# Experts' outputs added to their tokens' rows by accumulating indirect DMAs

## What was changed

The scattered row becomes four words longer: token number, both probabilities and the first expert are carried along, so that each slot row knows its token. A DRAM sum of 1024 rows (and 128 more for padding rows) is seeded with `xres`. ScalarE scales a tile's result by the row's probability as it copies it out, and GpSimd adds it to the sum with an indirect DMA that accumulates; each waits for the one before. At the end one DMA from DRAM to DRAM copies the sum to the output. The last block with its gathers is gone. The four words are also part of the filling written during the attention layer, in 23 transfers in place of 16.

```diff
@@ -96,8 +96,9 @@
         sb0, _, sem0 = pool(whole)
         xres = sb0("xres", [P, NT, D])
         ident = sb0("ident", [P, P])
-        xs_d = nc.dram_tensor("slot_rows_scratch", (NS * P, D), F32).ap()
-        ys_d = nc.dram_tensor("slot_out_scratch", (NS * P, D), F32).ap()
+        W = D + 4
+        xs_d = nc.dram_tensor("slot_rows_scratch", (NS * P, W), F32).ap()
+        acc_d = nc.dram_tensor("out_sum_scratch", (TOK + P, D), F32).ap()
         z_ok, xs_zero = sem0("zeros_ready"), sem0("slot_rows_zeroed")
         ident0, ident_ok = sem0("ident_zeroed"), sem0("ident_ready")
 
...
@@ -199,7 +200,7 @@
             bias = {n: sb(n, [P, KD]) for n in ("bq", "bk", "bv")}
             bqs = sb("bq_scaled", [P, KD])
             bo = sb("bo_rows", [P, D])
-            zeros = sb("zeros", [P, D])
+            zeros = sb("zeros", [P, W])
             bankT = ps("bankT", [P, KC, P])
             bankJ = [ps(f"bankJ{i}", [P, CK]) for i in range(2)]
             bankS = [ps(f"bankS{i}", [P, CK]) for i in range(2)]
...
@@ -324,6 +325,10 @@
                                 pl.dma_start(bias[n][:, :], a["L0_xattn_" + n].rearrange("(k p) -> p k", p=P)).then_inc(b_in, 16)
                         pl.dma_start(bo[:, :], a["L0_xattn_bo"].partition_broadcast(P)).then_inc(b_in, 16)
                         pl.memset(zeros[:, :], 0.0).then_inc(z_ok, 1)
+                        pl.wait_ge(z_ok, 1)
+
+                        pl.iota(zeros[:, D:D + 1], pattern=[[0, 1]], base=TOK, channel_multiplier=1,
+                                allow_small_or_imprecise_dtypes=True).then_inc(z_ok, 1)
 
                     @block.tensor
                     def _(pe):
...
@@ -473,19 +477,18 @@
                 def _(sp):
                     def zero_rows(i):
 
-                        sp.dma_start(xs_d[ds(i * ZR, ZR), :].rearrange("(s p) d -> p s d", s=2),
-                                     zeros[0:ZR // 2, :].unsqueeze(1).to_broadcast([ZR // 2, 2, D])
-                                     ).then_inc(xs_zero, 16)
-                    sp.wait_ge(z_ok, 1)
+                        sp.dma_start(xs_d[ds(i * P, P), :], zeros[:, :]).then_inc(xs_zero, 16)
+                    sp.wait_ge(z_ok, 2)
+                    sp.dma_start(acc_d[TOK:TOK + P, :], zeros[:, 0:D]).then_inc(xs_zero, 16)
                     with sp.Fori(0, NT - 2) as t:
                         for b in range(2):
                             sp.wait_ge(t_mm, KD * (2 * t + b + 3))
                             sp.dma_start(ctxs[:, b, :, :], ctx_d[ds(2 * t + b + 4, 1)].rearrange(
                                 "g (k p) d -> p (g k) d", p=P)).then_inc(ctx_in[b], 16)
                             zero_rows(2 * t + b)
-                    for i in range(2 * (NT - 2), B):
+                    for i in range(2 * (NT - 2), NS):
                         zero_rows(i)
-                    sp.wait_ge(xs_zero, 16 * B)
+                    sp.wait_ge(xs_zero, 16 * (NS + 1))
 
                 @block.gpsimd
                 def _(pl):
...
@@ -1176,7 +1179,7 @@
         fetch = sb0("next_expert_wanted", [P, NS], I32)
         with ExitStack() as st:
             sb, ps, sem = pool(st)
-            xrow = sb("xn_rows", [P, NT, D])
+            xrow = sb("xn_rows", [P, NT, W])
             rw = sb("router_wT", [P, KD, E])
             rb = sb("router_b", [P, E])
             V_, W_, O_ = range(3)
...
@@ -1237,6 +1240,10 @@
             later, nexts = sb("expert_is_later", [P, NS, E]), sb("next_expert_minus_E", [P, NS])
             some = sb("next_expert_exists", [P, NS])
             tab_ok = sem("slot_tables_ready")
+            tab = sb("slot_row_facts", [P, NS, 4])
+            slot_p, slot_id = sb("slot_prob", [P, NS]), sb("slot_token", [P, NS], I32)
+            id_ok, tab_in, row_ok = sem("token_ids_ready"), sem("slot_row_facts_in"), sem("slot_row_tables_ready")
+            acc_in, row_chain = sem("out_sum_seeded"), sem("slot_row_chain")
             io_ok, bf_ok = sem("iota_ready"), sem("rows_before_ready")
             one_ok = sem("ones_ready")
             sel_ok, r_mm = sem("choices_ready"), sem("ranks_done")
...
@@ -1254,13 +1261,16 @@
                     for v, base, step in ((iE, -E, 1), (iJ, 0, P), (iS, 0, 1)):
                         pl.iota(v[:, :], pattern=[[step, v.shape[1]]], base=base, channel_multiplier=0,
                                 allow_small_or_imprecise_dtypes=True).then_inc(io_ok, 1)
+                    pl.iota(xrow[:, :, D:D + 1].rearrange("p t o -> p (t o)"), pattern=[[P, NT]], base=0,
+                            channel_multiplier=1, allow_small_or_imprecise_dtypes=True).then_inc(id_ok, 1)
                     pl.memset(ones[:, :], 1.0).then_inc(one_ok, 1)
                     pl.wait_ge(one_ok, 1)
 
                     pl.affine_select(out=before[:, :], in_=ones[:, :], compare_op=ALU.is_gt, fill=0.0,
                                      base=0, pattern=[[1, P]], channel_multiplier=-1).then_inc(bf_ok, 1)
 
-                    pl.wait_ge(xs_zero, 16)
+                    pl.wait_ge(xs_zero, 16 * (NS + 1))
+                    pl.wait_ge(id_ok, 1)
                     pl.wait_ge(pos_ok, 2)
                     for k in range(2):
                         for t in range(NT):
...
@@ -1314,6 +1324,8 @@
                     c.link(dve.tensor_scalar(den[:, :], e2[:, :], 1.0, None, ALU.add))
                     c.link(dve.reciprocal(prob2[:, 0, :], den[:, :]))
                     tt(prob2[:, 1, :], prob2[:, 0, :], e2[:, :], ALU.mult)
+                    for col, v in ((1, prob2[:, 0, :]), (2, prob2[:, 1, :]), (3, i1[:, :])):
+                        c.link(dve.tensor_copy(xrow[:, :, D + col:D + col + 1].rearrange("p t o -> p (t o)"), v))
 
                     dve.wait_ge(r_mm, 2)
                     c.link(dve.tensor_copy(cnt[:, :], bankC[:, 0:E]))
...
@@ -1418,7 +1431,7 @@
                     def rows(s, b):
                         sp.wait_ge(x_tr, s + 1)
                         plain(sp)
-                        sp.dma_start(xs[:, b, :], xs_d[ds(s * P, P), :]).then_inc(x_in2[b], 16)
+                        sp.dma_start(xs[:, b, :], xs_d[ds(s * P, P), 0:D]).then_inc(x_in2[b], 16)
 
                     def step(s, b, rows_of_next=True):
 
...
@@ -1443,6 +1456,8 @@
                     sp.wait_ge(sc_done, 16 * 2 * NT)
                     rows(0, 0)
                     rows(1, 1)
+                    sp.dma_start(tab[:, :, :], xs_d[:, D:W].rearrange("(s p) c -> p s c", p=P)).then_inc(tab_in, 16)
+                    sp.dma_start(acc_d[0:TOK, :].rearrange("(t p) d -> p t d", p=P), xres[:, :, :]).then_inc(acc_in, 16)
                     step(1, 1)
                     pairs = (last - 3) // 2
                     with sp.Fori(0, pairs) as i:
...
@@ -1450,18 +1465,30 @@
                             step(2 * i + 2 + h, h)
                     for s in range(2 + 2 * pairs, last):
                         step(s, s % 2)
+                    sp.wait_ge(o_st[last % 2], 16 * (last // 2 + 1))
+                    sp.dma_start(out_d.rearrange("(p t) d -> p (t d)", p=P),
+                                 acc_d[0:TOK, :].rearrange("(p t) d -> p (t d)", p=P)).then_inc(done, 16)
+                    sp.wait_ge(done, 16)
 
                 @block.gpsimd
                 def _(pl):
                     route_pool(pl)
 
+                    pl.wait_ge(row_ok, 2)
+                    pl.wait_ge(acc_in, 16)
+
                     def step(s, b):
+
+                        if not (isinstance(s, int) and s == 0):
+                            pl.wait_ge(o_st[1 - b], 8 * (s + b))
+                        pl.tensor_copy(now_id[:, b:b + 1], slot_id[:, ds(s, 1)]).then_inc(now_ok, 1)
+                        pl.wait_ge(now_ok, s + 1)
                         pl.wait_ge(o_cp, 1 + s + 1)
                         plain(pl)
-                        pl.dma_start(ys_d[ds(s * P, P), :], osb[:, b, :]).then_inc(o_st[b], 16)
-                    tiles(pl, 0, step)
-                    pl.wait_ge(o_st[0], 16 * ((NS + 1) // 2))
-                    pl.wait_ge(o_st[1], 16 * (NS // 2))
+                        pl.indirect_dma_start(acc_d, bass.IndirectOffsetOnAxis(ap=now_id[:, b:b + 1], axis=0),
+                                              osb[:, b, :], None, compute_op=ALU.add).then_inc(o_st[b], 16)
+                    step(0, 0)
+                    tiles(pl, 1, step)
 
                 @block.tensor
                 def _(pe):
...
@@ -1545,7 +1572,9 @@
                         act.wait_ge(used, PCS + out_piece(s) + 1)
                         if stored:
                             act.wait_ge(o_st[b], (s - b) * 8)
-                        act.activation(osb[:, b, :], bankO[:, :], ACT.Copy).then_inc(o_cp, 1)
+                        if isinstance(s, int) and s == 0:
+                            act.wait_ge(row_ok, 2)
+                        act.activation(osb[:, b, :], bankO[:, :], ACT.Copy, scale=slot_p[:, ds(s, 1)]).then_inc(o_cp, 1)
 
                     def y_high(s):
```

(51 more changed lines are left out.)

## What the kernel has to compute

```python
def _L0_ffn_ref(x, router_w, router_b, W, V, W_out):
    ...
    router_logits = x_flat @ router_w.T + router_b
    top_vals, top_ids = jax.lax.top_k(router_logits, TOP_K)
    top_probs = jax.nn.softmax(top_vals, axis=-1)
    ...
    for e in range(N_EXPERTS):
        tok, slot = jnp.nonzero(top_ids == e, size=CAPACITY, fill_value=(N, 0))
        w = probs_pad[tok, slot][:, None]
        xin = x_pad[tok]
        a = xin @ W[e]
        b = xin @ V[e]
        y = a * (b * jax.nn.sigmoid(b)) @ W_out[e]
        out = out.at[tok].add(y * w)
    return out[:N].reshape(Bq, Tq, D)
...
x = x + _L0_ffn_ref(_layernorm(x, axis=-1), L0_ffn_router_w, L0_ffn_router_b, L0_ffn_W, L0_ffn_V, L0_ffn_W_out)
```

## The kernel as it stood

| | |
|---|---|
| median of 3 runs | 1923.55 us (1922.89 to 1924.87) |
| the profiled execution: own time, span | 1925.69 us, 1923.8 us |
| busy share of the span: TensorE, VectorE, ScalarE, GpSimd | 87%, 72%, 56%, 27% |
| scatters to the slot rows: first issued, last issued | 1435.33 us, 1454.62 us |
| rows of tiles 0 and 1 requested from | 1457.44 us |
| rows of tiles 0, 1, 2 turned by TensorE at | 1460.25, 1478.01, 1495.25 us |
| one tile in the middle of the loop | 17.8 us |
| last matmul ends about | 1886.5 us |

### Profiler output for the unedited kernel

One profiled execution on the slowest core, in us unless ns is written; L12 is line 12 of the kernel. 1 busy time (PEld: TensorE's weight loads), 2 busy tenths in 40 slices (PEclk: granted clock), 3 DMA queues, 4 the chain that ended last, 5 costly groups with the idle time before them and its releaser, 6 DMA issues. The chain is left out here.

```text
span 1923.8 us, 26956 instructions
## 1 busy us (share of the span) xinstructions
PE 1676.8 (87%) x7634; PEld 1267.9 (66%) x7634; DVE 1394.5 (72%) x2431; ACT 1079.7 (56%) x1945; POOL 525.6 (27%) x696
## 2 busy tenths in 40 slices
PE   6799999999999986598799798888745999999991
PEld 4488888888888864365376365444344888888881
DVE  4254655546555452499999999999944999999983
ACT  3644444444444434566566666654414888888871
POOL 0200000000000003288688688677612000000003
PEclk9999999999999987799799799889956999999996
DMA  5000011000110004411210210200082355362104
GB/s 202 22 30 31 30 48 41 30 30 30 47 52 21 1 1 125 132 55 53 69 53 19 106 45 23 89 1 1 0 290 77 120 197 200 122 244 77 33 17 142
DMA packets 84032, 139.72 MB, mean 73 GB/s; under 512 B 8112, under 2 KB 41024, under 8 KB 83952
## 3 DMA queue, kind: packets, MB, share of 16 engines
q1 hardware_dynamic: 78496, 121.27, 18.6%
q0 software_dynamic: 5456, 17.54, 2.8%
HBM read 227.27 MB, written 18.48 MB: 128 GB/s over the span
## 5 line engine op out<-in xcount | busy, mean ns | idle before, releaser
L877 POOL TENSOR_TENSOR state_C<-state,BC_rows 128x256 f32<-128x256 f32 x512 | 391.5, 765 | 166.4 <-DVE state L1159 156.2
L958 PE MATMUL bankY<-state_C,ident 128*128 128x256 f32 x1024 | 360.1, 450 | 86.8 <-POOL state_C L877 84.5
L1159 DVE TENSOR_TENSOR_SCAN state<-dA,bank_dx 128x256 f32<-128x256 f32 x512 | 345.6, 675 | 13.5 <-DVE bank_dx L1117 8.6
L958 PEld LDWEIGHTS bankY<-state_C,ident 128*128 128x128 f32 x1024 | 184.5, 208 | 242.0 <-POOL state_C L877 200.8
L1045 ACT ACTIVATE dA<-delta,channel_params 128x252 f32<-128x252 f32 x512 | 248.2, 501 | 131.4 <-DVE state L1159 129.1
L642 DVE TENSOR_REDUCE neg_max<-bankS 128x1 f32<-128x512 f32 x128 | 88.3, 691 | 216.9 <-PE bankS L507 211.6
L1117 DVE TENSOR_TENSOR bank_dx<-bank_dx,BC_rows 128x256 f32<-128x256 f32 x512 | 211.1, 413 | 1.1
L246 PE MATMUL bankJ<-Wv_HL,ctxT_HL 128*128 128x512 f32 x768 | 193.2, 402 | 1.5 <-DVE ctxT_HL L259 1.5
L246 PE MATMUL bankJ<-ctxT_HL,Wk_HL 128*128 128x512 f32 x768 | 192.0, 399 | 0.0
L850 POOL DMA_DIRECT2D channel_params<-in_L_attn_A_log x1 | 0.9, 911 | 642.3 <-POOLq L126 642.3
L246 PEld LDWEIGHTS bankJ<-Wv_HL,ctxT_HL 128*128 128x128 f32 x768 | 143.6, 192 | 30.8 <-issue 1.9
(11 more groups left out here) (207 smaller groups left out, 2803.4 us busy)
## 6 DMA issues: line engine op xcount, KB each, us to landing
Ve<-in_L_ffn_V SPq DMA_DIRECT2D x25, 2048.0 KB
We<-in_L_ffn_W SPq DMA_DIRECT2D x25, 2048.0 KB
Woe<-in_L_ffn_W_out SPq DMA_DIRECT2D x25, 2048.0 KB
ctx_rows<-in_ctx SPq DMA_DIRECT2D x16, 1024.0 KB, 6.0
Win<-in_L_attn_W_in SPq DMA_DIRECT2D x64, 256.0 KB, 3.1
BC_rows<-bc_scratch SPq DMA_DIRECT2D x16, 1024.0 KB, 10.8
slot_rows_scratch<-zeros SPq DMA_DIRECT2D x16, 368.0 KB
slot_rows<-slot_rows_scratch SPq DMA_DIRECT2D x23, 256.0 KB, 2.8
```

The costliest lines, as they stand in the source:

```text
L877: pl.tensor_tensor(hc[:, n % 4, :], hs[:, n % 4, :], BC[:, q % 2, 1, n, :], ALU.mult).then_inc(hc_ok, 1)
L958: pe.matmul(bankY[j % 2][:, 0:QT], ident[:, :], hc[:, n % 4, :], start=(n == 0), stop=(n == N - 1)).then_inc(y_mm, 1)
L1159: dve.tensor_tensor_scan(hs[:, n % 4, :], dA[:, i % NA, :], bx[i % NX], 0.0, ALU.mult, ALU.add).then_inc(sc, 1)
```

## Expected

The loop was taken as bound by VectorE and TensorE together, with GpSimd idle. The tail gives 18.5 us, less about 1 and up to 0.5 paid early: net about 18 us less, 1905.5 us, range 1898 to 1913.

## Measured

New time over old: 0.9899, so faster.

The changed kernel took 1903.11 us (median of 4 runs, 1899.3 to 1907.85); beside it the kernel before took 1923.22 us. The ratio is 0.9899 (95% interval 0.9885 to 0.9914): 19.4 us less, with an interval of 16.5 to 22.1 us. The forecast was 1905.5 us.

What follows compares the result with a forecast made beforehand.

Steps and rivals of the forecast that it cites:

- the tail was 36.1 us from the last store's issue: Behind the last tile: store landing, block change, sixteen gathers, last adds and a store, from 1887.73 to 1923.8, 36.1 us.
- The replacement at 17.5 us: At the end: one accumulating indirect store, then one 2048 KB DRAM-to-DRAM transfer, together 17.5 us against 36.1.
- The 6.0: Last accumulating store: a plain 256 KB store's landing of 5.5 us plus 0.5 for the longer issue.
- The 11.5: Final 2048 KB DRAM copy: about 11.5 us, from large transfers of 1024 KB in 6.0 and 2048 KB in 13.1.
- the accumulates would be free in the loop: Middle of the expert loop: one indirect DMA and a tiny copy per tile cost nothing; GpSimd idle for 361 us.
- The early cost: Before and early in the loop: five small VectorE operations about 1 us; longer scattered rows and three copied columns up to 0.5.
- the table of 2944 pieces of 16 bytes and the seed would hold up nobody: SyncE's queue at the loop's start: tile 2's rows are turned about 37 us after that place, so no stall expected.
- The way to a slower kernel: Table and seed hold the queue, tiles 0 to 2 wait some 20 us, last accumulate slow: 1930 us; chance slower 0.05.
- The sum: Whole kernel: the tail's gain less the costs paid early, net about 18 us less.
- The tail's 18.5 us: Behind the last tile: the gain from replacing 36.1 us by 17.5 us, put at 18.5 us.

## Review

### Why the prediction was right

The main cause of the measured 19.4 us is the tail behind the last tile. From the last tile's copy out of PSUM to the end the kernel took 37.3 us before and 14.8 after, 22.4 us less. The old tail was 1.2 us to the store's issue, 2.3 for its landing, 4.4 for the change of block to the first gather, 20.3 from the first gather's issue to the last's, 5.1 to VectorE's last adds, 1.5 for these and 2.5 to the end. So its largest part was the serial issue of 16 gathers by GpSimd, 1.27 us apart in the median and 1.36 in the mean: with half of them left out the kernel took 1912.67 us against 1923.34, 11 us less (ratio 0.9943, 0.9927 to 0.996). The rest of the sum is what the change adds: with its early parts alone (the longer rows, the table read, the seed of the sum and VectorE's five operations) the kernel took 1927.12 us against 1923.34 (ratio 1.0021, 1.0011 to 1.0031). -22.4 and +4.0 make -18.4, inside the interval of the measured difference (16.5 to 22.1 us). The 22.4 comes from one profiled execution of each kernel. In the two other kernels that kept the old tail as it was it took 36.4 and 35.9 us, so the gain there is 21 to 22.4 us, and the sum -17 to -18.4.

Step by step:

- **That the tail was 36.1 us from the last store's issue, and went away whole.** Right: behind the last tile the new timeline shows one accumulating store and one copy in DRAM, and nothing else.
- **The replacement at 17.5 us: 6.0 for the accumulating store, 11.5 for the 2048 KB copy.** Too dear by 4 us: from 1884.12 to 1888.56 the last accumulate took 4.4 us, and from 1888.56 to the end the copy took 8.9.
  - The 6.0 was the median landing of a plain store, 5.5 us, and 0.5 for the longer issue. It had two wrong parts of opposite sign. That median mixes two stretches: a plain store landed after 6.4 us while the core's transfers moved 196 GB/s (1510 to 1660 us), and after 2.3 us while they moved 27 GB/s (1760 to 1880 us), as it did at the end. An accumulating one landed after 7.2 and 4.6 us in the same stretches, and after 4.4 at the end. So the addition and the indirect address cost some 2 us and not 0.5, and the store without traffic beside it 3 us less than assumed. That the accumulates' median over the loop, 5.9 us, came out close to the forecast is luck.
  - The 11.5 came from a weight load that GpSimd issued (2048 KB, 13.1 us) and from half-size loads (6.0 us), both of which would give more, 12 to 13. The copy in DRAM was issued by SyncE, with no other transfer beside it, and landed after 8.6 us; which of these differences made it faster, no run separates. The Trainium skill, page "DMA: Bandwidth & Descriptors", section "Anatomy of one DMA — SWDGE (gpsimd) path", has a fit of 2.0 us plus bytes over 436e3 per us, which for 2 MiB is an estimate of 6.8 us. The fit is for GpSimd's DMAs, and this transfer was issued by SyncE and both read and wrote DRAM; the measured 8.6 us decides.
- **That the accumulates would be free in the loop.** Right: a tile of the middle takes 17.8 us before and after, VectorE's wait per tile stays at 0.7 us, and GpSimd still waits 213 us in all for ScalarE's results. Each accumulate waits for the one before it, and that wait (98 us over 20 tiles) lies in GpSimd's idle time. The prediction said that VectorE and TensorE bind the loop together; from 1510 to 1660 us TensorE shows as busy for all of the 150 us and VectorE for 142 and 143, before and after, so TensorE binds it there more than VectorE, which has a little room. The Trainium skill, page "DMA: Bandwidth & Descriptors", section "Rules for kernel authors", says why the wait between accumulates is wanted: an accumulate reads its destination and writes it later, and a write that lands between is lost, so the earlier DMA's semaphore is waited for. No run here left the wait out.
- **The early cost at about 1 us for five VectorE operations plus up to 0.5.** Right in place, too small in size. The trace shows 1.5 us at that place: TensorE's wait for the first weight piece of tile 1 grew from 2.41 to 3.92 us, 1.0 us for the operations and the rest a longer wait behind them. Timed, the early parts cost 4.0 us (2 to 6), and with the wider rows and the finer fill alone the kernel took 1924.23 us against 1923.28 (1.0002, 0.9993 to 1.0011). So the cost comes mostly with the table read, the seed and the row tables. Between 1.5 us and the timed 2 to 6 us a gap is left that no stage of the single profiled executions shows. The ten executions with the early parts had a mean granted clock of TensorE of 0.925, the thirteen of the kernel before beside them 0.928, so part of the gap may lie in the layers ahead; it wasn't settled.
- **That the table of 2944 pieces of 16 bytes and the seed would hold up nobody.** Right: they landed 4.3 and 9.8 us after issue, and tile 2's rows were turned at once after tile 1's multiplications. The way to a slower kernel, a blocked queue, didn't occur.
- **The sum.** The tail's 18.5 us less 1 to 1.5 paid early is 17 to 17.5, and the prediction wrote "about 18".

The two misses have opposite signs: the tail gave 2.4 to 3.8 us more than forecast, and the early parts cost 2.5 to 3 more. Of 18 us forecast 19.4 were measured, and the time came out 2.4 us from the forecast. The mechanism was right, but such closeness is partly luck.

### What to carry to other kernels

A combine step that gathers rows one indirect DMA after another behind the last tile is paced by GpSimd's issue, here 1.36 us in the mean for each 128 rows. Adding each tile's result to its destination as it is made moves the same work into GpSimd's idle time (it had 361 us of it in the loop here) and leaves one accumulate and one bulk copy at the end. Price what is left at the end from transfers that run alone: a median over a loop mixes busy and quiet stretches, here 6.4 and 2.3 us for the same store. Facts that the late step needs, such as a row's destination and weight, can travel with the row. The preparation that they need was paid here because TensorE was waiting for VectorE at that place; moved into a stretch where VectorE waits it might cost nothing, which wasn't tried.

### What the runs showed of the hardware

- An accumulating indirect DMA of 128 rows of 2 KB costs 0.6 us more to issue than the same without addition (1.57 against 0.97 us), and 1.7 us more until the next transfer can start (4.44 against 2.74 us).
- How long a store of 256 KB takes to land depends on the traffic beside it: with 196 GB/s moving on the core the plain store took 6.4 us and the accumulating one 7.2, with 27 GB/s 2.3 and 4.6 us. Without the addition the indirect store took 2.7 us in the quiet stretch.
- A copy of 2048 KB within DRAM by one DMA of SyncE, alone on the queues, landed after 8.6 us, 8.9 us to the end of the span. The load of 2048 KB from DRAM to SBUF that GpSimd issued in the same kernel took 11.7 us, and the seed from SBUF to DRAM that SyncE issued 9.8 us, both at other times; what makes the difference no run separates.
- Reading 2944 pieces of 16 bytes, 46 KB, landed after 4.3 us.
- A change of block between the last accumulate and the final copy cost about 2.3 us; between the landing of the last store and the first gather of the kernel before 4.4 us passed.
- Executions of code that the change hardly touches differ by some microseconds: the first scatter was issued between 1429.9 and 1436.9 us in seven profiled executions. At the two ends the granted clock from 900 to 1385 us was 0.93 and 0.88.
